# Feed-forward maxima: a running maximum over eight parts in place of one reduction

## The diff under test

ScalarE writes the absolute values of each part of `v` into a ring of four buffers, one part behind its activation. VectorE takes seven pairwise maxima, of 128 x 296 each, in the steps `b_f1c` and `b_f1d`. `vmaxs` is now counted seven times in a group, and `b_amax` on VectorE begins with the wait for TensorE's transposes. The ring lies in the memory of `vq`, which is free until the rounding.

```diff
@@ -172,6 +172,7 @@
         v = sb("v", [128, HC, T])
         vmax = sb("vmax", [128, T])
         vq = sb("vq", [128, HC, T], BF16)
+        vabs = vq[:].rearrange("p m t -> p (m t)").bitcast(F32).rearrange("p (j t) -> p j t", t=T)
         xT3 = sb("xT3", [128, DC, T])
         yT3 = sb("yT3", [128, DC, T])
         V3 = sb("V3", [PT, NT, D])
@@ -238,7 +239,7 @@
             tok_mm=3, h0=3, st1=3, mv1=3, eps1=1, rstd1=1, xn1=3, hb=1, xT1_ps=1, xT1=1, proj_mm=6, proj_sb=6,
             prods=3, sc_mm=1, smx=9, pexp=1, prT_ps=1, prTs=1, ex_mm=3, pv=5, op_mm=3, h1=3,
             st2=3, mv2=3, eps2=1, rstd2=1, xn2=3, qs1=5, xqs=3, diag1=1, xTq_ps=1, deq_ps=1, xqTs=1, deqBs=1,
-            f1_mm=8, deq=8, cact=8, cv1=8, cv2=8, silu=8, vmaxs=1, vT_ps=1, qs2=5, diag2=1, scb_ps=1,
+            f1_mm=8, deq=8, cact=8, cv1=8, cv2=8, silu=8, vab=8, vmaxs=7, vT_ps=1, qs2=5, diag2=1, scb_ps=1,
             vsc=2, vqs=2, f2_mm=3, h2=3, st3=3, mv3=3, eps3=1, rstd3=1, xn3=3, xT3_ps=1, xT3s=1,
             yT_ps=1, vv_ps=1, yTs=1, v3s=1, s3_mm=1, s3=3, p3=3, rr=1, pT3_ps=1, pT3s=1, pv3_mm=3, h3=3,
             st4=3, mv4=3, eps4=1, rstd4=1, xn4=3, xT4_ps=1, xT4s=1, lg_mm=1, lg=1,
@@ -898,11 +899,19 @@
                         dst = yc[:, m % RING, :].rearrange("p (n s) -> p n s", s=S)
                         inc(A(dst, hpad[:, m % RING, :, 1:S + 1], ACT.Identity, bias=convb[:, m:m + 1],
                               scale=convw[:, m, 1:2]), "cact")
-                    if m >= 3:
+                    if 3 <= m < HC + 3:
                         need(act, "cv2", g, m - 2)
                         if m == 3:
                             need(act, "vqs", g - 1)
                         inc(A(v[:, m - 3, :], yc[:, (m - 3) % RING, :], ACT.Silu), "silu")
+                    if m >= 4:
+                        j = m - 4
+                        need(act, "silu", g, j + 1)
+                        if j == 0:
+                            need(act, "f2_mm", g - 1)
+                        if j >= 4:
+                            need(act, "vmaxs", g, max(j - 4, 1))
+                        inc(A(vabs[:, j % 4, :], v[:, j, :], ACT.Abs), "vab")
 
             def b_f1a(g):
                 convolved(g, 0, 3)
@@ -914,7 +923,7 @@
                 convolved(g, 6, HC)
 
             def b_f1d(g):
-                convolved(g, HC, HC + 3)
+                convolved(g, HC, HC + 4)
 
             def c_cols3(g):
                 need(act, "xT3_ps", g)
@@ -1158,11 +1167,20 @@
                         y = yc[:, j % RING, :].rearrange("p (n s) -> p n s", s=S)
                         need(dve, "cact", g, j + 1)
                         inc(d.scalar_tensor_tensor(y, hpad[:, j % RING, :, 0:S], convw[:, j, 0:1], y, ALU.mult, ALU.add), "cv1")
-                    if m >= 3:
+                    if 3 <= m < HC + 3:
                         j = m - 3
                         y = yc[:, j % RING, :].rearrange("p (n s) -> p n s", s=S)
                         need(dve, "cv1", g, j + 1)
                         inc(d.scalar_tensor_tensor(y, hpad[:, j % RING, :, 2:S + 2], convw[:, j, 2:3], y, ALU.mult, ALU.add), "cv2")
+                    if m >= 6:
+                        j = m - 5
+                        need(dve, "vab", g, j + 1)
+                        if j == 1:
+                            need(dve, "vT_ps", g - 1)
+                        else:
+                            need(dve, "vmaxs", g, j - 1)
+                        inc(d.tensor_tensor(vmax[:], vabs[:, 0] if j == 1 else vmax[:], vabs[:, j % 4], ALU.max), "vmaxs")
+
 
             def b_f1a(g):
                 convolved(g, 0, 3)
@@ -1174,11 +1192,9 @@
                 convolved(g, 6, HC)
 
             def b_f1d(g):
-                convolved(g, HC, HC + 3)
+                convolved(g, HC, HC + 5)
 
             def b_amax(g):
-                need(dve, "silu", g)
-                inc(d.tensor_reduce(vmax[:], v[:].rearrange("p m t -> p t m"), AX, ALU.max, apply_absolute_value=True), "vmaxs")
                 need(dve, "vT_ps", g)
                 d.tensor_reduce(am2[:, 0:2], psB[0:PT, 0, 0:256].rearrange("p (i k) -> p i k", k=128), AX, ALU.max)
                 inc(d.tensor_reduce(am2[0:ROWS[2], 2:3], psB[0:ROWS[2], 0, 256:384], AX, ALU.max), "qs2")
```

## What the kernel has to compute

```python
def act_quant(x):
    scale = 127.0 / jnp.clip(jnp.max(jnp.abs(x), axis=-1, keepdims=True), 1e-05)
    return jnp.clip(jnp.round(x * scale), -128, 127) / scale

h = bit_linear(x, w1)
h = depthwise_conv1d(h.transpose(0, 2, 1), conv_w, conv_b)
h = h.transpose(0, 2, 1)
h = jax.nn.silu(h)
return bit_linear(h, w2)          # act_quant(h) is taken here
```

## Baseline

| | |
|---|---|
| median of 3 runs | 442.48 us (442.3 to 443.04) |
| the profiled execution | 443.42 us, span 441.6 us |
| mean granted TensorE clock | 0.81 of full speed |
| busy: PE, DVE, ACT, POOL | 332.8, 282.7, 124.0, 122.1 us |
| chain that ended last | PE 34%, DVE 29%, DMA 15%, issue 12%; the reduction at L1181 4% |
| the reduction (L1181, 128x296 from 128x2368) | 4 times, 4700 ns each, 18.8 us |
| one activation of a part (L905) | 32 times, 442 ns |
| ScalarE's table loads | 1283 ns each |

### Profiler output for the unedited kernel

One profiled execution on the slowest core, in us unless ns is written; L12 is line 12 of the kernel. 1 busy time (PEld: TensorE's weight loads), 2 busy tenths in 40 slices (PEclk: granted clock), 3 DMA queues, 4 the chain that ended last, 5 costly groups with the idle time before them and its releaser, 6 DMA issues.

```text
span 441.6 us, 6583 instructions
## 1 busy us (share of the span) xinstructions
PE 332.8 (75%) x1788; PEld 270.0 (61%) x1789; DVE 282.7 (64%) x892; ACT 124.0 (28%) x254; POOL 122.1 (28%) x146
## 2 busy tenths in 40 slices
PE   0989696846989569898583836574648999999993
PEld 0676574545768358677462525452417999999992
DVE  3069456887789788797886687603713556666662
ACT  1013004810168010492101750011003333333320
POOL 7020014010320201382105502261330243444444
PEclk9988587775999558996557875686586999999998
DMA  8899982000099000013910201020112344444433
GB/s 276 305 313 335 336 257 85 1 0 1 1 370 447 28 1 1 0 42 106 323 49 4 53 0 30 0 56 21 25 41 73 50 73 62 71 73 74 69 48 36
DMA packets 32468, 45.67 MB, mean 103 GB/s; under 512 B 5965, under 2 KB 29690, under 8 KB 31802
## 3 DMA queue, kind: packets, MB, share of 16 engines
q1 hardware_dynamic: 23238, 37.11, 25.4%
q0 software_dynamic: 7968, 5.92, 9.3%
q10 hardware_dynamic: 1236, 2.33, 1.6%
HBM read 22.17 MB, written 23.14 MB: 103 GB/s over the span
## 4 chain that ended last, share of the span: by engine, by line
PE 34%; DVE 29%; DMA 15%; issue 12%; POOLq 4%; POOL 3%; ACT 2%; ACTq 1%; SPq 0%; DVEq 0%
DMA out_rows<-front,yrow 10%; PE psA L562 5%; DVE vmax L1181 4%; DMA inb<-in_inb 3%; PE psA L598 3%; PE psB L700 3%; POOLq L494 3%; PE psA L638 3%; PE psB L713 2%; DVE lnst L1021 2%; PE psB L721 2%; PE psB L745 2%; DVE v L1191 2%; POOL dispatched L480 2%; PE psB L667 1%
## 5 line engine op out<-in xcount | busy, mean ns | idle before, releaser
L500 POOL DMA_INDIRECT out_rows<-front,yrow x26 | 40.3, 1550 | 72.4 <-DVE front L1378 35.9
L789 PEld LDWEIGHTS psB<-xT,v 128*128 128x128 f32 x416 | 52.3, 198 | 3.0 <-ACT xT L967 1.7
L789 PE MATMUL psB<-xT,v 128*128 128x128 f32 x416 | 52.9, 282 | 0.9 <-ACT xT L967 0.9
L798 PE MATMUL psA<-mw,hpad 128*128 x208 | 49.5, 381 | 0.8 <-DVE hpad L1367 0.8
L432 POOL TENSOR_SCALAR lnv<-lnmv 111x3 f32<-111x3 f32 x16 | 3.8, 235 | 149.3 <-DVE lnmv L1024 149.3
L562 PE MATMUL psA<-tokw,front 128*111 128x256 f32 (+1 forms) x144 | 33.2, 391 | 11.7 <-DMA mw<-in_posr 11.7
L798 PEld LDWEIGHTS psA<-mw,hpad 128*128 128x128 f32 x208 | 37.5, 190 | 5.5 <-issue 1.4
L480 POOL DMA_INDIRECT dispatched<-xs,slotu x24 | 33.8, 1407 | 15.5 <-DVE slotu L1296 8.8
L562 PEld LDWEIGHTS psA<-tokw,front 128*111 128x111 f32 (+1 forms) x144 | 24.8, 173 | 18.9 <-issue 11.4
L1367 DVE TENSOR_SCALAR hpad<-psB,mb 128x128 f32<-128x128 f32 x104 | 29.3, 344 | 6.1 <-PE psB L789 5.2
L963 ACT ACTIVATE v<-mw 128x1024 f32 x26 | 27.5, 1057 | 18.6 <-issue 18.6
(11 more groups left out here) (239 smaller groups left out, 652.8 us busy)
## 6 DMA issues: line engine op xcount, KB each, us to landing
dispatched<-padrow SPq DMA_DIRECT2D x5, 2470.0 KB, 21.4
mw<-in_mw SPq DMA_DIRECT2D x2, 4096.0 KB, 18.3
front<-in_pat SPq DMA_DIRECT2D x4, 888.0 KB, 5.2
front<-dispatched SPq DMA_DIRECT2D x26, 130.0 KB, 2.3
out_rows<-padrow SPq DMA_DIRECT2D x1, 3328.0 KB
mw<-in_w1f SPq DMA_DIRECT2D x1, 1024.0 KB, 9.4
mw<-in_w2f SPq DMA_DIRECT2D x1, 1024.0 KB, 10.6
front<-in_mb SPq DMA_DIRECT2D x1, 1024.0 KB, 6.1
```

What stands on the lines that cost most here:

```text
L500: p.indirect_dma_start(out=out, out_offset=bass.IndirectOffsetOnAxis(ap=yrow[:, q:q + 1], axis=0), in_=yb[:, j, :], in_offset=None, comput ...
L789: ins = mm(psB[:, j, f * 128:(f + 1) * 128], w1s[:, j, c, f * 128:(f + 1) * 128], xbT[:, j, c, :], start=(c == 0), stop=(c == DC - 1))
L798: ins = mm(psA[:, 2 + j, 0:D], hTe[:, j, f, :], mw2[:, bass.ds(e, 1), f, :], start=(f == 0), stop=(f == FFC - 1))
```

## Forecast, written ahead of the run

VectorE and ScalarE were taken to work without a gap around the reduction, with TensorE waiting on the chain; 1.7 + 1.8 + 2.7 - 1.7 = 4.5 us, taken as 4.0, gave 446.5 us, range 443.0 to 449.5 us.

## On the chip

Run time went up by 2.6%.

The changed kernel took 455.43 us, the median of four runs (454.66 to 456.19), against 442.76 us for the kernel before beside it: a ratio of 1.0265, with a 95% interval of 1.0232 to 1.0298. It is slower by 12.7 us. (This ratio and the later ones are estimated over the single runs and differ a little from the quotient of the medians, which is 1.0286 here.) The profiled execution took 454.66 us, with a span of 452.9 us against 441.6 us.

What follows compares the result with a forecast made beforehand.

Steps and rivals of the forecast that it cites:

- The direction and its reason: Groups 0 to 2: maxima ahead of the products delay the transposes by 1.7, 1.8 and 2.7 us; slower by over 0.2%: 0.76.
- The sum of the two engines: Group 2: VectorE's seven maxima, about 3.0 us, and ScalarE's absolute values, 0.37 us each, move the products from 198.25 to 201.8.
- the forecast's own other case: VectorE's 3.0 us alone count, partly filling its waits of 1.0 to 1.3 us ahead of the products; 441.2 us.
- From their start to the end of the matmuls it was 6.5 us: Group 2: this length, added to products starting at 201.8, puts the transposes at 208.3, not 205.66: 2.7 us later.
- Group 3 had its sign right: Group 3: nothing stands between, so the transposes begin near 260.7, not at 262.36, a gain of 1.7 us.
- The way to the other side: ScalarE's additions hide under waits for VectorE; groups give -0.3, +0.2, +1.1, -2.3 us, 441.2 us; faster by over 0.2%: 0.14.

## Afterwards

### Why the prediction missed

**The main cause.** The change put seven maxima on VectorE ahead of the products of queries and keys, which TensorE needs next. With the maxima moved back behind the products, and ScalarE's eight absolute values left as the change has them, the kernel took 440.3 us, against 455.4 us for the change and 442.7 us for the kernel before. So the place of the maxima, not their work or ScalarE's, makes the loss. It does so in two ways, in each of the three groups in which the first attention runs beside the feed-forward layer: the products start 3.5 to 4.0 us later, and TensorE's 36 score matmuls behind them, which had taken 4.1 to 5.1 us, take 5.8 to 7.8 us at a lower granted clock. The old reduction of 4.7 us ran on VectorE while TensorE did its 36 score matmuls; the last of the maxima ran while TensorE had nothing to do.

**The direction and its reason were right.** It was said that the reduction stood behind the products and cost little there, that TensorE had only 0.9 to 2.0 us to gain by an earlier maximum in groups 0 to 2, and that the products would come later. A stage is counted here from ScalarE's copy of the scales `deqB`, ahead of a group's eight parts. From there to the products the kernel before took 15.3 to 15.5 us; the changed one took 3.5, 3.65 and 4.0 us more. For group 2 the forecast was 3.55 us.

**The sum of the two engines was nearly right, and that both matter was right.** It was said that ScalarE's absolute values come at 0.37 us each, four ahead of the copies of queries and keys and four behind, and that the last maximum waits for the last of them. The trace has 439 ns for one alone and 0.77 us for two, and VectorE waiting 6.0 us for them in all. By the forecast the last maximum of group 2 ended 18.4 us into its stage; it ended at 18.95 us. It was also said that VectorE works without a gap around the reduction; in the kernel before it stood idle for 1.0 to 1.3 us ahead of the products, which the forecast's own other case used, and for 1.07 us behind the reduction. That neither engine does it alone is shown by the halves: the seven maxima in place but taken without absolute values gave 443.8 us (1.005 of before), the absolute values alone 445.3 us (1.0063 of before), both 1.0265. Absolute values that nobody awaits delay the products by nothing (15.5 us into the stage, as before), and maxima that await only the activations delay them by 1.35 to 2.3 us; a maximum that must await the last absolute value delays them by 3.5 to 4.0 us. The Trainium skill says in "ScalarE: Activation LUTs", section "Table sets: the hidden batching unit", that cheap functions, the absolute value among them, are in every table set. The trace agrees: there are nine table loads of 1283 ns before and nine after. The Trainium skill also gives, in "ScalarE: Activation LUTs", section "What ACT_TABLE_LOAD costs", 186 ns + 0.833 ns per element for an activation with immediate scale and bias; that is an estimate of 433 ns for 296 elements, and the trace has 439.

**The step that failed: "From their start to the end of the matmuls it was 6.5 us", taken as fixed.** This was said of group 2, from the start of the products, and the time of each of the three groups was carried over to the changed kernel, as if a late start did not alter the matmuls. From the start of the products to the end of the 36 matmuls it was 5.5, 5.65 and 6.5 us before; to the start of the transposes of the maxima right behind them it was 6.7, 8.0 and 8.8 us after. That is 5.8 us in sum, and it is all of the gap in the stages. With the starts as measured and the old lengths, the four groups would have lost 1.56 + 1.88 + 3.10 - 2.02 = 4.5 us, which is also what the forecast had before it rounded down to 4.0; 4.5 + 5.8 = 10.3, and 10.3 us is what the stages lost. The 5.8 us alone would have moved the forecast from 446.5 to 452.3 us, past the 449.5 us at the end of its range. What happened: before, TensorE went from the projections straight into the 36 matmuls; now it stood idle for 2.9, 3.2 and 3.6 us, and the granted clock over the matmuls was 0.69, 0.56 and 0.50. At the lower of the two levels, 1.2 GHz, the 36 took 7.84 us. Keeping TensorE busy in that wait with matmuls that nobody reads, with the products just as late, brought them to 4.2 us at clocks of 0.97 and 0.99 in groups 1 and 2, and the kernel to 449.7 us (1.0128 of before, 1.0044 to 1.0212). So close to half of the loss is the clock, and the rest is the delay itself. How close is not known well, as the interval is wide and the filling left group 0 at 6.0 us. The Trainium skill says in "TensorE: Matmul & The Clock Gate", section "Part 1: The HAM clock gate (the "warmup" mystery)", that the throttled state is the default and activity releases it. The trace agrees in the changed kernel: 1.00 in group 2 while TensorE worked on the projections, 0.50 for the matmuls behind its longest idle wait there. But a wait is not the only thing that goes with a lower clock: in the kernel before, the 36 of group 2 had 0.77 and took 5.14 us with no wait ahead of them.

**Group 3 had its sign right and nearly its size.** No products stand there, and the transposes begin 2.0 us earlier in the stage, where 1.7 us were forecast.

**The way to the other side did not happen.** It was said that ScalarE's work might hide and VectorE's 3 us count alone, at 441.2 us. The kernel without the absolute values is that case: its products were late by 1.35 to 2.3 us, but the 36 matmuls again took 5.0 to 6.3 us, and it came out at 443.8 us: its stages lost 1.1 us, where this case was forecast to gain 1.3. This forecast, too, took no slower matmuls into account.

**What stays open.** The changed kernel's median is 12.7 us above that of before and its span only 11.3 us longer than the profiled one of before; the stages account for 10.3 us. Four filling matmuls held the clock in groups 1 and 2, at 0.97 and 0.99. In group 0 three of them ended 0.31 us early, and the 36 matmuls still took 6.0 us at 0.67; with six of them and no gap the 36 took 4.6 us at 0.88, but started 2.1 us late. Whether the gap or the shorter filling made the difference wasn't tried.

### What to carry to other kernels

Look first at what a long instruction runs beside: the 4.7 us reduction stood where TensorE had its own 4 to 5 us of work, and spreading it over the time before saved VectorE busy time and cost 12.7 us. The same seven maxima in the old place gained 0.7% (0.4 to 1.0%): split the work, but leave it behind what the next engine waits for. When a change makes TensorE wait some 3 us ahead of a run of matmuls, price those matmuls twice, at full and at half clock.

### What was not expected of the hardware

- The 36 small matmuls took 4.08 us where the granted clock was 1.00 and 7.84 us where it was 0.50. With no wait ahead of them they took 4.1 to 5.1 us, with an idle wait of 1.4 to 1.8 us 5.0 to 6.3 us, and with one of 2.9 to 3.6 us 5.8 to 7.8 us.
- A float32 matmul of 128x512 took about 0.88 us at full clock (seven in 6.17 us) and is recorded as two.
- A reduction of 128x2368 elements with a stride took 4.70 us; seven pairwise maxima of 128x296 in a row took 3.9 us, each waiting for the one before (two in 1.04 us).
